# Map normalisation, gating copies and inner-learning rows: operations reordered and moved between engines in a two-layer decoder

### What does this kernel compute?

```python
def _expmap0_split(u):                       # layer 0 attention, per head of 8
    mink = -u[..., :1] ** 2 + jnp.sum(u[..., 1:] ** 2, axis=-1, keepdims=True)
    nomin = jnp.sqrt(jnp.maximum(mink, 1e-08))
    time = jnp.cosh(nomin)
    space = jnp.sinh(nomin) * u[..., 1:] / nomin
    return (time, space)
# layer 0 experts: route every token by its best gate
scores = jnp.max(gates, axis=1)
idx = jnp.argmax(gates, axis=1)
# layer 1 inner learning, on rows h = (x - mean(x)) / sqrt(var(x) + 1e-5)
xq, xk, xv = (proj(wq), proj(wk), proj(wv))
Z1 = xk_c @ W + bb
x_hat = (Z1 - mu) / std
...
out = xq_c + g * ((Zq - mu2) / std2) + be
```

### Which lines change?

Four edits. In the attention body, three scalar operations of the map become tensor-tensor operations on broadcast columns, 1/norm comes from ScalarE as exp(-0.5 log) in place of VectorE's reciprocal of norm, the map's exponentials stand ahead of those of L3 and T2 on ScalarE, and on VectorE `back_vector` of L2 stands ahead of the series and that of T1 ahead of the source values. In gating the copies of rows go from GpSimd to ScalarE. The unread products are 24, they were 30. In the inner-learning stage the rows are normalised by a subtraction and a multiplication, both tensor-tensor, in place of one operation with two scalars.

```diff
+    norm_floor = sb("norm_floor", [P, 1])
+    to_all = lambda ap: ap[:, 0:1].broadcast_to([P, n_h])
...
-        nc.vector.tensor_scalar(m_mink[:, :], m_x[:, :], 1e-8, None, ALU.max).then_inc(S["mink"], 1)
+        nc.vector.tensor_tensor(m_mink[:, :], m_x[:, :], to_all(norm_floor), ALU.max).then_inc(S["mink"], 1)
...
-        nc.vector.tensor_scalar(m_x[:, :], m_mink[:, :], 1.0, None, ALU.min).then_inc(S["map_v"], 1)
-        nc.vector.tensor_scalar(m_small[:, :], m_mink[:, :], 1.0, None, ALU.is_lt).then_inc(S["map_small"], 1)
+        nc.vector.tensor_tensor(m_x[:, :], m_mink[:, :], to_all(one), ALU.min).then_inc(S["map_v"], 1)
+        nc.vector.tensor_tensor(m_small[:, :], m_mink[:, :], to_all(one), ALU.is_lt).then_inc(S["map_small"], 1)
...
         nc.scalar.activation(m_en[:, :], m_norm[:, :], ACT.Exp, scale=-1.0).then_inc(S["exps"], 1)
+        nc.scalar.activation(m_rn[:, :], m_log[:, :], ACT.Exp, scale=-0.5).then_inc(S["exps"], 1)
...
-        nc.vector.reciprocal(m_rn[:, :], m_norm[:, :]).then_inc(S["map_e"], 1)
...
                 turned_scalar(act, S, U, "T1", 0)
+                map_exps_scalar(act, S, U)
                 exp_scalar(act, S, U, "L3")
                 exp_scalar(act, S, U, "T2")
-                map_exps_scalar(act, S, U)
...
                 map_norm_vector(dve, S, U)
+                back_vector(dve, S, U, "L2")
                 map_series_vector(dve, S, U)
-                back_vector(dve, S, U, "L2")
+                back_vector(dve, S, U, "T1")
                 src_values_vector(dve, S, U, 0)
-                back_vector(dve, S, U, "T1")
                 map_scale_vector(dve, S, U)
...
-        def hidden_gpsimd(pool, g):
+        def hidden_scalar(act, g):
...
-            nc.gpsimd.tensor_copy(hid_cur[:, g % 2, :].rearrange("c (b s) -> c b s", s=SEQ), dense_T[:, g * GB:(g + 1) * GB, :])\
-                .then_inc(S["hid_cur"], 1)
+            nc.scalar.activation(hid_cur[:, g % 2, :].rearrange("c (b s) -> c b s", s=SEQ), dense_T[:, g * GB:(g + 1) * GB, :],
+                                 ACT.Copy).then_inc(S["hid_cur"], 1)
...
-                unread_products(pe, 30)
+                unread_products(pe, 24)
...
+                hidden_scalar(act, 0)
+                hidden_scalar(act, 1)
                 for g in range(GROUPS + 1):
                     rstd_scalar(act, g)
                     exp_scalar(act, g - 1)
                     unit_turned_scalar(act, g)
+                    hidden_scalar(act, g + 2)
...
-                for g in range(-2, GROUPS + 1):
-                    hidden_gpsimd(pool, g + 2)
-                    scatter_gpsimd(pool, g - 1)
+                for g in range(GROUPS):
+                    scatter_gpsimd(pool, g)
...
-            nc.vector.tensor_scalar(x_norm[:, n % RING, 1:], x_all[:, n, 1:], ln_moments[:, n % RING, 0:1],
-                                    ln_small[:, n % RING, 1:2], ALU.subtract, ALU.mult).then_inc(S["normed"], 1)
+            unit_row = x_norm[:, n % RING, 1:]
+            nc.vector.tensor_tensor(unit_row, x_all[:, n, 1:], ln_moments[:, n % RING, 0:1].broadcast_to([P, C - 1]),
+                                    ALU.subtract).then_inc(S["row_less_mean"], 1)
+            dve.wait_ge(S["row_less_mean"], n + 1)
+            nc.vector.tensor_tensor(unit_row, unit_row, ln_small[:, n % RING, 1:2].broadcast_to([P, C - 1]), ALU.mult)\
+                .then_inc(S["normed"], 1)
```

More of the change, by code:

```diff
@@ L337, in _ @@
                 nc.vector.memset(eps6[:, :], 1e-6)
+                nc.vector.memset(norm_floor[:, :], 1e-8)
                 nc.vector.memset(m.zero_row[:, :], 0.0)
@@ L710, in map_scale_vector @@
             return
-        dve.wait_ge(S["exps"], 2)
+        dve.wait_ge(S["exps"], 3)
         nc.vector.tensor_tensor(m_cosh2[:, :], m_ep[:, :], m_en[:, :], ALU.add).then_inc(S["cosh2"], 1)
         nc.vector.tensor_tensor(m_sinh2[:, :], m_ep[:, :], m_en[:, :], ALU.subtract).then_inc(S["map_e"], 1)
-        nc.vector.reciprocal(m_rn[:, :], m_norm[:, :]).then_inc(S["map_e"], 1)
-        dve.wait_ge(S["map_e"], 2)
+        dve.wait_ge(S["map_e"], 1)
         nc.vector.scalar_tensor_tensor(out=m_s[:, :], in0=m_sinh2[:, :], scalar=0.5, in1=m_rn[:, :],
                                        op0=ALU.mult, op1=ALU.mult).then_inc(S["map_e"], 1)
-        dve.wait_ge(S["map_e"], 3)
+        dve.wait_ge(S["map_e"], 2)
         nc.vector.scalar_tensor_tensor(out=m_p[:, :], in0=m_p[:, :], scalar=1.0, in1=m_s[:, :],
                                        op0=ALU.add, op1=ALU.subtract).then_inc(S["map_e"], 1)
-        dve.wait_ge(S["map_e"], 4)
+        dve.wait_ge(S["map_e"], 3)
         dve.wait_ge(S["map_small"], 1)
         nc.vector.tensor_tensor(m_p[:, :], m_p[:, :], m_small[:, :], ALU.mult).then_inc(S["map_e"], 1)
-        dve.wait_ge(S["map_e"], 5)
+        dve.wait_ge(S["map_e"], 4)
         nc.vector.tensor_tensor(m_s[:, :], m_s[:, :], m_p[:, :], ALU.add).then_inc(S["map_s"], 1)
@@ L1843, in hidden_gpsimd @@
             if g >= 2:
-                pool.wait_ge(S["hid_turned"], g - 1)
-            nc.gpsimd.tensor_copy(hid_cur[:, g % 2, :].rearrange("c (b s) -> c b s", s=SEQ), dense_T[:, g * GB:(g + 1) * GB, :])\
-                .then_inc(S["hid_cur"], 1)
+                act.wait_ge(S["hid_turned"], g - 1)
+            nc.scalar.activation(hid_cur[:, g % 2, :].rearrange("c (b s) -> c b s", s=SEQ), dense_T[:, g * GB:(g + 1) * GB, :],
+                                 ACT.Copy).then_inc(S["hid_cur"], 1)
         def hidden_turn_tensor(pe, g):
```

### What did one profiled run look like?

The page is one execution under the profiler, slowest core; times in us unless marked ns, Lnnn a source line. Parts: engine busy times, 40 slices in busy tenths (PEclk is TensorE's granted clock), DMA queues, the critical chain, the costliest instruction groups (busy, mean ns, idle before and its releaser), DMA issues. The chain is left out here.

```text
span 2102.9 us, 41380 instructions
## 1 busy us (share of the span) xinstructions
PE 1752.7 (83%) x15854; PEld 1249.6 (59%) x15854; DVE 1531.1 (73%) x3312; ACT 1002.3 (48%) x1961; POOL 778.1 (37%) x493
## 2 busy tenths in 40 slices
PE   1568778778787789996797999999999469999997
PEld 1346556455565568876575787777877235445443
DVE  3578888788887535667635999999997368888863
ACT  1656757758667444442233444444443234444442
POOL 0545737648457210115404656665653000000000
PEclk9578778887786789995698999999999579999999
DMA  2110101101103043000120000000000000000000
GB/s 78 48 47 3 49 6 44 49 6 44 49 2 89 2 103 113 1 1 10 48 73 21 5 7 6 6 7 6 7 2 2 10 5 11 11 11 11 11 6 10
DMA packets 91849, 53.49 MB, mean 25 GB/s; under 512 B 19941, under 2 KB 87045, under 8 KB 91655
## 3 DMA queue, kind: packets, MB, share of 16 engines
q1 hardware_dynamic: 89608, 46.65, 8.0%
q0 software_dynamic: 2048, 4.20, 0.7%
HBM read 25.21 MB, written 25.62 MB: 24 GB/s over the span
## 5 line engine op out<-in xcount | busy, mean ns | idle before, releaser
L2490 ACT ACTIVATE arena<-upper_banks 128x512 f32<-128x512 f32 x128 | 75.9, 593 | 163.1 <-PE upper_banks L2450 161.4
L3001 ACT ACTIVATE arena<-lower_banks,moe_b 128x512 f32<-128x512 f32 x128 | 87.9, 686 | 136.0 <-PE lower_banks L2991 126.5
L465 ACT ACTIVATE arena<-upper_banks 128x512 f32<-128x512 f32 x192 | 107.2, 592 | 82.1 <-PE upper_banks L436 54.2
L578 POOL TENSOR_TENSOR score_mha<-score_mha,row_max_mha 128x1024 f32<-128x1024 f32 x64 | 121.3, 1901 | 56.4 <-DVE row_max_mha L516 56.4
L436 PE MATMUL upper_banks<-ident,score_mha 128*128 128x128 f32 x512 | 108.5, 359 | 26.9 <-ACT score_mha L562 13.4
L2406 POOL TENSOR_TENSOR arena<-arena,fw_g 128x1024 f32<-128x1024 f32 x32 | 103.5, 3235 | 70.0 <-DVE arena L2393 70.0
L3017 PE MATMUL upper_banks<-arena,moe_w 128*128 128x512 f32 x256 | 124.6, 595 | 0.0
L2991 PE MATMUL lower_banks<-c_xT,moe_w 128*128 128x512 f32 x256 | 123.1, 598 | 0.0
L3010 DVE TENSOR_TENSOR arena<-arena,lower_banks 128x512 f32<-128x512 f32 x128 | 86.7, 682 | 49.7 <-ACT arena L3001 47.8
L2420 POOL TENSOR_TENSOR arena<-arena 128x1024 f32<-128x1024 f32 x32 | 103.5, 3233 | 51.4 <-DVE arena L2415 51.4
L436 PEld LDWEIGHTS upper_banks<-ident,score_mha 128*128 128x128 f32 x512 | 77.7, 183 | 65.1 <-issue 33.8
(11 more groups left out here) (490 smaller groups left out, 5006.7 us busy)
## 6 DMA issues: line engine op xcount, KB each, us to landing
routed_rows<-zero_row SPq DMA_DIRECT2D x9, 2048.0 KB, 9.3
ctx_cur<-in_ctx_dram SPq DMA_DIRECT2D x16, 256.0 KB, 2.8
arena<-routed_rows SPq DMA_DIRECT2D x39, 64.0 KB, 1.8
expert_rows<-arena SPq DMA_DIRECT2D x39, 64.0 KB, 1.6
moe_w<-in_L_ffn_W_dram SPq DMA_DIRECT2D x2, 1024.0 KB
out_dram<-arena SPq DMA_DIRECT2D x8, 256.0 KB, 2.3
arena<-in_mask_Bx1x1xS_ff_dram SPq DMA_DIRECT2D x16, 64.0 KB, 2.7
arena<-in_L_ffn_W_dram SPq DMA_DIRECT2D x8, 128.0 KB
```

What stands on the lines that cost most here:

```text
L465: nc.scalar.activation(PT[:, 4 * half:4 * half + 4, :], pair[2][:, 512 * half:512 * half + 512].rearrange("k (p q) -> k p q", p=4), ACT.Copy)\
L578: nc.gpsimd.tensor_tensor(sc, sc, bcast(row_max[stream][:, u % ring[stream], :], 2, SEQ), ALU.subtract)\
L3001: nc.scalar.activation(plan.hid[:, e % plan.ring, c, :], bank(i % 2), ACT.Relu, bias=w["moe1_b1"][:, e, c:c + 1])\
```

### How long did it take before?

| | |
|---|---|
| median of 3 runs | 2104.88 us (2099.97 to 2109.03) |
| the profiled execution's own time | 2104.67 us |
| its span in the trace | 2102.9 us |
| PE (matmuls) busy | 1752.7 us, 83% |
| DVE busy | 1531.1 us, 73% |
| ACT busy | 1002.3 us, 48% |
| POOL busy | 778.1 us, 37% |
| mean granted TensorE clock | 0.872 |

### Did it help?

The edit saved 0.52% of the run time.

The changed kernel takes 2095.74 us (median of 6 runs, 2093.74 to 2100.57), against 2108.81 us for the kernel before in the same rounds (2099.97 to 2109.74): ratio 0.9948, 95% interval 0.993 to 0.9965. That is about 11 to 13 us less, where 38 us were forecast. The profiled execution took 2094.14 us, its span 2092.5 us, against 2102.9 us.

A forecast was written before the change was run, and what follows sets the result against it. VectorE was taken to set the order near the end of the attention bodies, TensorE's products to bound the steady inner-learning tiles. Attention 27, inner learning 5, gating 5 and unread products 1 make 38 us off 2104.9: 2067 us, range 2042 to 2090.

The forecast's parts named there:

- the attention bodies: Six full attention bodies: 4.5 us saved in each, 3.9 us of waiting and 0.6 us of cold products, 27 us in all.
- The first failing step: Attention map: tensor-tensor operations in place of two scalar ones of about 1.82 us each; others of 128x128 take 0.29 us.
- 3.9 us off the wait: End of each full attention body: about 3.9 us of TensorE's 4.36 us standstill would go.
- The second failing step: Attention bodies: the removed wait counted as time saved, plus some 0.6 us a body through fewer cold products.
- Inner learning, forecast 5 us: Inner-learning stage: only filling and draining the pipeline gain, 5 us, though VectorE loses 1.8 us of work a tile.
- the steady tiles are bound by its products, and VectorE's saving turns into waits: Inner-learning stage: TensorE, busy for 350.00 of 350 us, sets the pace, so 57 us less VectorE work gains nothing there.
- about 0.5: Inner-learning row normalisation on VectorE: about 0.5 us a tile for the new operations against 2.23 us before.
- My low end: Inner-learning tiles bound by VectorE after all: up to 1.5 us a tile more goes, giving 2042 us.
- Gating, forecast 5 us: Gating: with the copies on ScalarE, six groups gain about 0.8 us each, 5 us.
- Unread products, forecast 1.3 us: Unread products in gating: six fewer, of 9.19 us for 30, end 1.3 us earlier.
- The strongest rival: Attention and expert tiles: earlier map exponentials delay L3 and T2, fewer unread products keep the clock low; 2120 us, slower 0.03.

### Why was the prediction wrong?

The direction was right. 38 us were forecast, about 11 to 13 us came, and 18 to 19 of the missing 25 to 27 us are one term, the attention bodies.

**Attention, forecast 27 us; 7.7 us in the six full bodies by the traces, and 9 us for this part measured alone (2097.8 against 2106.8 us, ratio 0.9954).** The forecast per body was 3.9 us less waiting and 0.6 us less in products. The first failing step was "replaces the slow operations by tensor-tensor ones (other 128x128 operations of this chain take 0.29 us)". The 1.82 us of a 128x128 operation was not a property of its kind. It is a wait: VectorE's operation ends within 0.2 us of the end of GpSimd's tensor operation beside it. The 0.29 us rows that I compared with stood in a stretch in which GpSimd was idle. With the kinds alone changed and the order kept, both operations took 1.88 us, TensorE's wait stayed at 5.2 us and the kernel took 2111.5 us against 2106.8 us. With the scalar kinds put back into the changed kernel it took 2092.5 us, no slower than with the new ones (2095.7 us); the second of them, moved behind the release, took 0.22 us there though it was of the scalar kind.

The Trainium skill, SBUF — State Buffer, section "Who interferes with whom", says that a VectorE operation with two SBUF inputs contends with a GpSimd operation that reads SBUF, that scalar operations and casts can do so in their two-port modes, and that one with at most one SBUF input outside these modes does not; whichever starts second is blocked until the other ends. By that rule, the trace agrees: in the changed kernel's body the first operation of the map that was changed (map_mink), with two SBUF inputs, took 1.88 us, and in the same body the reciprocal out of the accumulator bank beside a subtraction took 0.26 us.

The main cause of the measured gain is the new order and placing of the attention body's operations. Releasing L2's bank ahead of the map's series took TensorE's wait before the T1 products from 5.01 us to 3.19 us in a body at like clock, 1.8 us, and that body fell from 83.8 us to 81.5 us. Part of the attention gain may come from the reciprocal and the exponentials on ScalarE; these were not tried by themselves. I had expected 3.9 us off the wait. The other 2.1 us stay because GpSimd still holds two operations ahead of the release in this body and in three others, map_mink for 1.88 us and the scaling of L2's reciprocals for 1.46 us instead of 0.23 us: the operations moved up into the second subtraction's time. With that subtraction of GpSimd cut to one column (which leaves part of the computation out) the scaling took 0.23 us, the wait fell on to 1.94 us and the kernel took 2083.4 us, 12 us less than the changed kernel. Of the 13.3 us that its six bodies lost, TensorE's standing still made 6.3 us and faster products 7.0 us, so the 12 us are not the price of that hold alone.

The second failing step was to count a removed wait as time saved and to add 0.6 us a body for fewer cold products. In the six bodies TensorE stood still for 13.4 us less (23.4 us forecast), but its products took 5.7 us more (3.6 us less forecast); these two make the 19.3 us that are missing by the traces. In the third body a wait of 5.0 us was gone altogether and the body was 0.4 us shorter, as its products took 70.7 us at a granted clock of 0.71 and 66.2 us at 0.78 before: a slower TensorE came to them when the bank was already free, so part of the standing still was exchanged for longer products. Bodies of the changed kernel at a granted clock of 0.83 took 81.5 us and those at 0.71 to 0.77 took 82.4 to 84.8 us. In the traces of the four other kernels that have this order and all of GpSimd's subtractions, TensorE stood still for 11.2 to 13.5 us less than before, while its products took from 0.4 us less to 3.3 us more. So the lost waits repeat from run to run, and what the products take back of them does not. A removed wait at the end of a body does not settle at which of its two levels the clock stands in the rest of it; what does is not shown.

**Inner learning, forecast 5 us; 1 us lost from its first gather to the end of the kernel.** The step "the steady tiles are bound by its products, and VectorE's saving turns into waits" was right, but there was no saving, as the price of "about 0.5" us for the two new operations left out GpSimd beside them: the subtraction alone takes 2.29 us in the mean, a wait for GpSimd again, and the multiplication adds 0.29 us. Filling and draining therefore gain nothing. With both operations off VectorE the next one took the wait over (0.34 to 2.44 us) and the period of a tile stayed 15.39 us. With about 0.9 us of TensorE's products left out the period fell to 14.84 us and the kernel to 2080.5 us: TensorE is the bound, and another one is close behind, since only 0.55 us of the 0.9 us came. My low end rested on VectorE being the bound; it is not. It was also added up wrongly: 1.5 us for each of 32 tiles would be 48 us below 2067 us, 2019 us and not 2042 us.

**Gating, forecast 5 us; 2.9 us.** Right in kind: the cast of the slots fell from 1.47 us to 0.17 us once GpSimd had no copy beside it. The size was off. I counted six groups at 0.8 us from one held cast; only three of the eight casts were held before, and four groups became shorter, from 6.14 to 6.18 us each to 5.52 to 5.59 us, as VectorE now waits up to 0.57 us a group for TensorE's transposes of the rows. **Unread products, forecast 1.3 us; 1.4 us.** 30 products that nobody reads took 9.19 us, 24 take 7.80 us, and the first transposes of the expert tiles, 0.38 us for two in either kernel, did not slow down.

The strongest rival, a kernel slower than before, did not come about: ScalarE did reach the exponential of L3 later (436.95 us in place of 435.51 us in the fourth body), but TensorE's waits for it came to 2.0 us in all bodies together and to 1.8 us before, the longest 1.1 us.

### What carries over to other kernels?

Where a small VectorE operation takes far longer than its size, look at what GpSimd runs beside it and compare the two ends; if they agree, look for another time or for fewer GpSimd operations, and not for another kind of operation. An operand in the accumulator banks may help too: the reciprocal that reads them was not held, but moving one there was not tried. Take the price of an operation from a row that has the same neighbour on GpSimd. When such an operation is moved or removed, name the next one with SBUF operands in VectorE's order: it can inherit the wait. Add up a wait that TensorE loses and the time of its products apart from each other, and do not count on the second.

### What did the runs show of the hardware?

The length of a hold is not set by the size of the held operation: a scaling of 128x16 took 1.46 us beside a subtraction of 1.95 us, and before the change a cast of 128x4 took 1.47 us in gating, from 0.38 us ahead of GpSimd's copy of 1.04 us to 0.05 us behind its end. Reductions were not held: one of 128x1024 took 1.20 to 1.22 us in every part of the attention bodies. GpSimd's operation on 128x1024 took 1.90 us with one operand broadcast along the rows. With two full operands it took 2.35 us in the first tile of the inner learning and 3.27 us in the steady tiles; whether VectorE beside it makes the difference was not tried.
